# Sums of squares on ScalarE in place of VectorE's maximum for the scale of expert weights

### What does this kernel compute?

```python
x = x + gat(layernorm(x), adj)   # x 128x64x256; softmax over each 64-node graph, then elu
x = x + ffn(layernorm(x))        # 8 experts, each token sent to its best 2
# one expert, of width 512:
h = silu(xt @ w1) * (xt @ w3)
y = y + g[:, None] * (h @ w2)
```

### Which lines change?

The maximum over the weights on VectorE goes. ScalarE squares each matrix (times 2^-32) with a running sum per partition, writing its unneeded output where the high part goes later; the exponent of the scale is derived from the largest of these sums. The squares stand in the odd step, the first two ahead of the attention's exponentials. The high parts move from the odd step to the next even step, and all three low parts stand there behind the second residual. The scale itself moves behind the routing. SyncE's order is unchanged.

```diff
 # SyncE
-                sp.wait_ge(wmax_ready, it + 1)
-                sp.dma_start(wtop.rearrange("a (p m) -> (a p) m", p=P), wmax[:]).then_inc(wtop_stored, 16)
+                sp.wait_ge(wsq_ready, 3 * (it + 1))
+                sp.dma_start(wtop.rearrange("a (p m) -> (a p) m", p=P), wsq[:]).then_inc(wtop_stored, 16)
 # ScalarE
+            def weights_squares(e, m):
+                act.wait_ge(w_loaded, 48 * (e + 1))
+                after(act, wtop_stored, 16 * e)
+                v.activation(wall[:, bass.ds(e * WE + 2 * m * WM, WM)], wst[:, m, :], ACT.Square, scale=2.0 ** -32,
+                             accum_out=wsq[:, m:m + 1]).then_inc(wsq_ready, 1)
...
                     x_turned(front, 1)
+                squared = k % 2 == 1 and k > 1 and here.exists(NG)
+                halved = k % 2 == 0 and back.exists(NG) and not (back.known and back.number == 1)
+                if squared:
+                    weights_squares(here.pair, 0)
+                    weights_squares(here.pair, 1)
+                if halved:
+                    split_weights(back.pair, 0)
+                    split_weights(back.pair, 1)
                 if here.exists(NG):
                     att_exp(here)
                 if front.exists(NG):
                     projected(front, 1)
+                if squared:
+                    weights_squares(here.pair, 2)
+                if halved:
+                    split_weights(back.pair, 2)
...
-                if scaled_here(k) and here.exists(NG):
-                    split_weights(here.pair, 0)
-                    split_weights(here.pair, 1)
-                    split_weights(here.pair, 2)
 # VectorE
-                v.tensor_reduce(wmax[:], wst[:], AX_X, ALU.max, apply_absolute_value=True).then_inc(wmax_ready, 1)
...
-                cw.link(v.tensor_scalar(ebf[:], ebits[:], 27.0 * 2 ** 23, None, ALU.max))
-                v.tensor_scalar(sbits[:, bass.ds(it, 1), :].rearrange("p a b -> p (a b)"), ebf[:], -1.0,
-                                268.0 * 2 ** 23, ALU.mult, ALU.add).then_inc(wscale_ready, 1)
+                cw.link(v.tensor_scalar(ebits[:], ebits[:], 3.0 * 2 ** 23, 0.5, ALU.add, ALU.mult))
+                cw.link(v.tensor_scalar(ebits[:], ebits[:], 0x7F800000, None, ALU.bitwise_and))
+                v.tensor_scalar(sbits[:, bass.ds(it, 1), :].rearrange("p a b -> p (a b)"), ebits[:], -1.0,
+                                174.0 * 2 ** 23, ALU.mult, ALU.add).then_inc(wscale_ready, 1)
...
-                if not odd and ready.exists(NG) and not (ready.known and ready.number == 0):
-                    weights_low(ready.pair, 2)
...
                     residual(back, 1)
+                if not odd and ready.exists(NG) and not (ready.known and ready.number == 0):
+                    for m in range(3):
+                        weights_low(ready.pair, m)
+                if back.exists(NG):
                     stats2(back, 2)
                     stats2(back, 3)
-                if scaled_here(k) and here.exists(NG):
-                    weights_scale(here.pair)
...
                     route(Group(q, k - 3))
                 if scaled_here(k) and here.exists(NG):
-                    weights_low(here.pair, 0)
-                    weights_low(here.pair, 1)
-                if not odd and k > 0 and here.exists(NG):
-                    weights_max(here.pair)
+                    weights_scale(here.pair)
```

More of the change, by code:

```diff
@@ L162, in gat_moe_kernel @@
         wst = sb("wst", [P, 3, WM])
-        wmax = sb("wmax", [P, 3])
-        wmaxa = sb("wmaxa", [P, 3])
+        wsq = sb("wsq", [P, 3])
+        wnorms = sb("wnorms", [P, 3])
         wtops = sb("wtops", [P, P, 3])
@@ L167, in gat_moe_kernel @@
         sbits = sb("sbits", [P, NE, 3], I32)
-        ebf = sb("ebf", [P, 3])
         hsum = sb("hsum", [P, NE])
@@ L337, in gat_moe_kernel @@
         w_loaded = sem("w_loaded")
-        wmax_ready = sem("wmax_ready")
-        wmaxa_ready = sem("wmaxa_ready")
+        wsq_ready = sem("wsq_ready")
+        wnorms_ready = sem("wnorms_ready")
         wtop_stored = sem("wtop_stored")
@@ L435, in load_adj, with spread_wsq @@
                     .then_inc(adj_loaded[g.slot2], 16)
-            def spread_wmax(it):
-                sp.wait_ge(wmax_ready, it + 1)
-                sp.dma_start(wtop.rearrange("a (p m) -> (a p) m", p=P), wmax[:]).then_inc(wtop_stored, 16)
+            def spread_wsq(it):
+                sp.wait_ge(wsq_ready, 3 * (it + 1))
+                sp.dma_start(wtop.rearrange("a (p m) -> (a p) m", p=P), wsq[:]).then_inc(wtop_stored, 16)
                 wait_apart(sp, wtop_stored, 16 * it + 16)
-                after(sp, wmaxa_ready, it)
+                after(sp, wnorms_ready, it)
                 sp.dma_start(wtops[:].rearrange("p q m -> p (q m)"), wtop.to_broadcast([P, P * 3])).then_inc(wtop_loaded, 16)
@@ L460, in step @@
                 if scaled_here(k) and here.exists(NG):
-                    spread_wmax(here.pair)
+                    spread_wsq(here.pair)
                 if k == -1:
@@ L757, in step @@
                     norm2(old, 3)
-                if scaled_here(k) and here.exists(NG):
-                    split_weights(here.pair, 0)
-                    split_weights(here.pair, 1)
-                    split_weights(here.pair, 2)
+                if k == -1:
+                    for m in range(3):
+                        weights_squares(0, m)
+                if k == 0:
+                    split_weights(0, 0)
+                    split_weights(0, 1)
+                    split_weights(0, 2)
             x_turned(Group(0, 0), 0)
@@ L858, in _ @@
             c3, c4, c5, cw = (Chain(dve, chain3, 2), Chain(dve, chain4, 12), Chain(dve, chain5, 5),
-                              Chain(dve, chainw, 2))
+                              Chain(dve, chainw, 3))
             def stats1(g, j):
@@ L1031, in place @@
                 c5.end()
-            def weights_max(it):
-                dve.wait_ge(w_loaded, 48 * (it + 1))
-                after(dve, wtop_stored, 16 * it)
-                v.tensor_reduce(wmax[:], wst[:], AX_X, ALU.max, apply_absolute_value=True).then_inc(wmax_ready, 1)
             def weights_scale(it):
@@ L1041, in weights_scale @@
                 dve.wait_ge(wtop_loaded, 16 * (it + 1))
-                v.tensor_reduce(wmaxa[:], wtops[:].rearrange("p q m -> p m q"), AX_X, ALU.max).then_inc(wmaxa_ready, 1)
-                dve.wait_ge(wmaxa_ready, it + 1)
-                cw.link(v.tensor_scalar(ebits[:], wmaxa[:].bitcast(I32), 0x7F800000, None, ALU.bitwise_and))
-                cw.link(v.tensor_scalar(ebf[:], ebits[:], 27.0 * 2 ** 23, None, ALU.max))
-                v.tensor_scalar(sbits[:, bass.ds(it, 1), :].rearrange("p a b -> p (a b)"), ebf[:], -1.0,
-                                268.0 * 2 ** 23, ALU.mult, ALU.add).then_inc(wscale_ready, 1)
+                v.tensor_reduce(wnorms[:], wtops[:].rearrange("p q m -> p m q"), AX_X, ALU.max).then_inc(wnorms_ready, 1)
+                dve.wait_ge(wnorms_ready, it + 1)
+                cw.link(v.tensor_scalar(ebits[:], wnorms[:].bitcast(I32), 0x7F800000, None, ALU.bitwise_and))
+                cw.link(v.tensor_scalar(ebits[:], ebits[:], 3.0 * 2 ** 23, 0.5, ALU.add, ALU.mult))
+                cw.link(v.tensor_scalar(ebits[:], ebits[:], 0x7F800000, None, ALU.bitwise_and))
+                v.tensor_scalar(sbits[:, bass.ds(it, 1), :].rearrange("p a b -> p (a b)"), ebits[:], -1.0,
+                                174.0 * 2 ** 23, ALU.mult, ALU.add).then_inc(wscale_ready, 1)
                 cw.end()
@@ L1084, in step @@
                     weights_low(0, 2)
-                ready = Group(q, k - 2)
-                if not odd and ready.exists(NG) and not (ready.known and ready.number == 0):
-                    weights_low(ready.pair, 2)
                 if here.exists(NG):
@@ L1100, in step @@
                     residual(back, 1)
+                ready = Group(q, k - 2)
+                if not odd and ready.exists(NG) and not (ready.known and ready.number == 0):
+                    for m in range(3):
+                        weights_low(ready.pair, m)
+                if back.exists(NG):
                     stats2(back, 2)
                     stats2(back, 3)
-                if scaled_here(k) and here.exists(NG):
-                    weights_scale(here.pair)
                 norm_variances(after_next, back)
@@ L1107, in step @@
                     score_columns()
-                if k == -1:
-                    weights_max(0)
                 if front.exists(NG):
@@ L1114, in step @@
                 if scaled_here(k) and here.exists(NG):
-                    weights_low(here.pair, 0)
-                    weights_low(here.pair, 1)
-                if not odd and k > 0 and here.exists(NG):
-                    weights_max(here.pair)
+                    weights_scale(here.pair)
+                if k == 0:
+                    weights_low(0, 0)
+                    weights_low(0, 1)
```

### What does the profiler show before the change?

How to read it: one execution, slowest core, us unless ns; L and a number is a source line. 1 busy time by engine, 2 the same in 40 slices (tenths; PEclk the granted TensorE clock), 3 DMA queues, 4 the chain that set the end, 5 groups by cost and what they waited for, 6 DMA issues and landing times.

```text
span 891.4 us, 23195 instructions
## 1 busy us (share of the span) xinstructions
PE 797.1 (89%) x6536; PEld 690.9 (78%) x6537; DVE 609.2 (68%) x1695; ACT 371.4 (42%) x744; POOL 505.7 (57%) x505
## 2 busy tenths in 40 slices
PE   7897788898764299999999999999999999899993
PEld 6676666666644299999999899989899898789982
DVE  5899988888988665656666565666476575466652
ACT  2675665664652143333343333333243343333330
POOL 4324878877876744545555454465465454454554
PEclk9999898789875599999999999999999999999997
DMA  6354475385453632323333223233233233233221
GB/s 167 108 169 149 135 252 179 129 256 179 130 186 132 225 105 86 113 75 108 99 89 108 75 82 97 73 106 100 59 106 92 67 111 97 56 113 95 82 66 53
DMA packets 76846, 105.02 MB, mean 118 GB/s; under 512 B 20206, under 2 KB 59246, under 8 KB 76786
## 3 DMA queue, kind: packets, MB, share of 16 engines
q1 hardware_dynamic: 56434, 52.63, 21.2%
q0 software_dynamic: 19776, 50.63, 16.5%
q10 hardware_dynamic: 576, 1.07, 0.3%
HBM read 61.50 MB, written 46.45 MB: 121 GB/s over the span
## 4 chain that ended last, share of the span: by engine, by line
PE 52%; DVE 19%; DMA 13%; issue 9%; POOL 3%; ACT 1%; SPq 1%; DVEq 1%; POOLq 1%; ACTq 0%
PE bank L1463 10%; PE bank L1465 10%; PE bank L1464 10%; PE bank L1490 5%; PE bank L1491 5%; PE bank L1492 5%; DMA wst<-in_L_ffn_W_dram 5%; DMA xs<-out_dram,yidx 4%; DVE wmax L1036 3%; DVE wall L1052 3%; PE bank L1450 3%; DMA out_dram<-xs,yidx 2%; DVE uu L918 2%; POOL disp L589 1%; DVE x1s L921 1%
## 5 line engine op out<-in xcount | busy, mean ns | idle before, releaser
L1463 PE MATMUL bank<-rows,wall 128*128 128x256 f16 (+1 forms) x1136 | 299.2, 268 | 3.5 <-DVE xs L1235 3.5
L1464 PE MATMUL bank<-rows,wall 128*128 128x256 f16 (+1 forms) x1136 | 299.1, 268 | 0.0
L1465 PE MATMUL bank<-rows,wall 128*128 128x256 f16 (+1 forms) x1136 | 299.1, 268 | 0.0
L651 POOL DMA_INDIRECT out_dram<-xs,yidx x128 | 129.4, 1011 | 156.3 <-DVE xs L1251 137.5
L790 ACT ACTIVATE exh<-xs 128x512 f16<-128x512 f32 (+1 forms) x142 | 86.4, 609 | 298.9 <-DVE xs L1235 298.9
L642 POOL DMA_INDIRECT xs<-out_dram,yidx x128 | 135.0, 1055 | 74.8 <-DMA out_dram<-xs,yidx 37.6
L589 POOL DMA_INDIRECT disp<-rows,idx x128 | 134.1, 1048 | 52.6 <-issue 41.9
L1251 DVE SCALAR_TENSOR_TENSOR xs<-bank,gate,xs 128x256 f32<-128x256 f32 (+1 forms) x142 | 66.0, 469 | 127.0 <-DMA xs<-out_dram,yidx 104.2
L1490 PE MATMUL bank<-wall,exh 128*128 x540 | 147.3, 273 | 0.5
L1491 PE MATMUL bank<-wall,exh 128*128 x540 | 147.3, 273 | 0.0
L1492 PE MATMUL bank<-wall,uu 128*128 x540 | 147.2, 273 | 0.0
(11 more groups left out here) (206 smaller groups left out, 1179.9 us busy)
## 6 DMA issues: line engine op xcount, KB each, us to landing
wst<-in_L_ffn_W_dram SPq DMA_DIRECT2D x24, 512.0 KB
x1s<-disp SPq DMA_DIRECT2D x36, 260.0 KB, 2.9
xs<-in_x_dram SPq DMA_DIRECT2D x16, 512.0 KB, 4.9
out_dram<-x1s SPq DMA_DIRECT2D x16, 512.0 KB, 5.4
whs<-disp SPq DMA_DIRECT2D x28, 260.0 KB
adjs<-in_adj_dram SPq DMA_DIRECT2D x16, 128.0 KB, 5.2
disp<-rows,idx POOLq DMA_INDIRECT x128, 4.3
xs<-out_dram,yidx POOLq DMA_INDIRECT x128, 2.8
```

The source lines that it names most:

```text
L651: v.indirect_dma_start(out_rows, bass.IndirectOffsetOnAxis(ap=tokens_of(t)[:, j:j + 1], axis=0), yr[t % 2][:, j, :], None, bounds_check=T - 1,
L1463: v.matmul(dst, hi, xh[:, k, :], start=(k == 0), stop=False)
L1464: v.matmul(dst, hi, xl[:, k, :], start=False, stop=False)
L1465: last = v.matmul(dst, lo, xh[:, k, :], start=False, stop=(k == KD - 1))
```

### How long did it take before?

| what | value |
| --- | --- |
| median time, three runs (range) | 895.38 us (893.37 to 896.79) |
| profiled execution, its time / its span | 893.17 us / 891.4 us |
| busy share of the span: PE, DVE, ACT, POOL | 89%, 68%, 42%, 57% |
| 117.17 to 150.22 us, one pair (33.05 us), busy: PE, DVE, ACT, POOL | 27.95, 29.67, 20.40, 26.60 us |
| 150.22 to 184.44 us, the next pair (34.22 us), busy: PE, DVE, ACT, POOL | 29.61, 29.83, 20.20, 27.63 us |
| POOL in the pair from 117.17 us: idle between indirect transfers | 5.1 us |
| first rows of an expert land, second stage starts | 306.8 us |

### What did the forecast say?

VectorE and GpSimd were taken to bound the first 300 us together, through the transfers; 2 us twice and 4 us five times, less some 2 us in the tail, made 22 us, so 917 us, between 899 and 936.

### Faster or slower?

Run time went up by 4.2%.

| | before | after |
| --- | --- | --- |
| median time, four runs (range) | 894.38 us (892.01 to 896.79) | 932.42 us (931.0 to 936.59) |
| ratio to before, 95% interval | | 1.0421 (1.039 to 1.0452) |
| span of the profiled execution | 891.4 us | 931.3 us |
| scores of the 6th group start | 87.40 us | 91.03 us |
| scores of the 16th (last) group start | 254.14 us | 286.42 us |

The kernel is slower by 38 us. The two spans differ by 39.9 us: 3.6 arise before the 6th group's scores, 28.7 in the ten steps from there to the 16th's, 3.6 from there to the first expert matmul, and 4.0 in the second stage.

What follows compares the result with a forecast made beforehand.

Steps and rivals of the forecast that it cites:

- The transfers come late: First 300 us: weights load starts near 183.7 us instead of 176.5, lands near 192; x and adjacency land near 193 us.
- VectorE and GpSimd bound the stretch together, through what the transfers deliver to them: First 300 us, 33 to 34 us a pair: VectorE busy 29.8 us, GpSimd 26.6 to 27.6 and nearly full with gaps.
- The squares ahead of the exponentials: Odd step on ScalarE: the exponentials stand behind two squares that wait for the weights; no separate size given.
- The sum: Seven weights loads, five with full dispatch: 2 us twice and 4 us five times, less some 2 us: 22 us.
- GpSimd's loop: First 300 us: the penalty waits for the adjacency, then 13 us to the powers; 37 to 39 us a pair.
- The ends: Outside the five full-dispatch loads: 2 us lost at each of two loads, some 2 us gained in the tail.
- The tail: End of the first stage: some 2 us gained, taken off the summed loss.
- The expert stage: Second stage, after the first 300 us: its time stays as before.

### Why was the prediction right on the outcome, and short on its size?

Forecast were 917 us and a range of 899 to 936; measured were 932.42 us, a loss of 38 us where 22 were forecast. The main cause of the loss is the place of the three low parts: VectorE makes them in one piece of 3.7 us in the middle of the even step, where before two stood at the odd step's end and one earlier in the even step. That move alone, made in the kernel before without any square on ScalarE, took it to 933.74 us (one run), so it suffices for a loss of this size. In the changed kernel, taking away both effects of the move told below gave back 17 of the 38 us; what the rest hangs on is open.

What the move does in the changed kernel is twofold, and only half of it was forecast:

- **The transfers come late (forecast, and seen).** The prediction had the weights load start some 7 us later, and x and the adjacency behind it about 7 us after VectorE needs x. In the trace after, VectorE waits 6.08 us for x in an odd step and GpSimd 6.12 us for the adjacency. x was issued 0.3 us behind the last weights transfer; the weights' first reader started at 171.30 us and that of x at 173.05 us, 8.0 us after its issue. From 80 to 300 us x took 7.6 us from issue to landing (the median), and 5.0 us in the run that issued it ahead of the weights. The Trainium skill, "DMA: Bandwidth & Descriptors", section "Queues, rings and completion order", says that on each DMA engine one ring's descriptors are taken in ring order; these times fit that, but engines shared by both transfers would give them too.
- **The diagonal comes late (missed).** The same 3.7 us stand ahead of the diagonal. From it a chain goes over TensorE's next matmuls, ScalarE's copies and the exponentials back to VectorE, some 10 us in an odd step. Before, VectorE's maximum over the weights (3.35 us) stood between the diagonal and the next step and covered part of that chain: from 80 to 300 us ScalarE's exponentials waited 27.5 us for VectorE's score maximum. After, nothing stands there and they waited 4.0 us. The matmuls waited 13.7 us for the diagonal where they had waited 0.9.

The two run side by side, so taking one away gains little. With a second place for the loaded weights, which lets them go out early, the wait for x was gone and the time was still 928.45 us: VectorE waited 36.1 us for the exponentials instead. With that and the low parts behind the diagonal it was 915.67 us. In the ten steps from the 6th to the 16th group's scores, of 28.7 us lost, the early load gave back 8.3 and the new place another 8.9.

That the time fell into the range owes something to luck: the forecast drew its loss from the late transfers, and without VectorE's wait for x the loss was still 31 us.

Point by point:

- **"VectorE and GpSimd bound the stretch together, through what the transfers deliver to them."** This is the step that failed: the transfers were one of two chains. With the weights issued behind x and the adjacency, and all else left, VectorE's wait for x was gone and the kernel took 935.15 us. GpSimd's wait for the adjacency went from the odd steps to the even ones, with 27.7 us against 30.2 from 80 to 300 us. So with the transfers in order another chain, that behind the late diagonal, holds the step.
- **The squares ahead of the exponentials.** The prediction named them as a wait. In one odd step of the trace after, at 174.49 us, the exponentials waited 1.00 us for VectorE's score maximum, the squares being done. Moving the squares behind them left the kernel with the second staging place at 927.79 us, since the spread of the sums then came later; the ten steps became 2.5 us shorter.
- **The sum.** GpSimd's loop was put at 37 to 39 us a pair; the five pairs took 38.25, 38.26, 42.01, 37.21 and 39.75 us, on average 39.10 against 33.35 before. The sum took 4 us for each of five, near the lower end of its own loop, where 5.75 were measured, and so 28.7 us in all instead of 20. Of these, 5.1 are a longer gap at the start of the loop's second pass (6.25 us against 1.12), for which the sum had no term.
- **The ends.** For the first two loads 4 us were forecast and 3.6 measured, but that agreement is luck: the loss stands whole already at the 2nd group's scores (35.38 us against 31.20), where the first expert's low parts end 4.2 us later than before, since its scale comes later. The tail was to give 2 us back and cost 3.6: in the chain that ended last, the last pair's scale and high parts stand ahead of ScalarE's copies of x1 for the routing. The expert stage was to stay and took 4.0 us longer, which no run explains; the ranges of the runs are about 5 us wide.

The windows of three pairs of the kernel after (duration, busy time of PE, PEld, DVE, ACT and POOL, granted clock):

```profile
84.20:122.45 38.25, 30.72 (x157) 24.09 (x157) 27.73 (x86) 23.81 (x56) 25.34 (x25) 0.82 0.57 167
122.45:160.71 38.26, 29.97 (x153) 22.94 (x152) 26.86 (x86) 22.80 (x55) 25.58 (x26) 0.81 0.55 165
160.71:202.72 42.01, 34.81 (x155) 26.58 (x154) 26.58 (x86) 22.95 (x54) 24.93 (x25) 0.73 0.53 153
```

VectorE's busy time fell by 3 us a pair, as a maximum of 3.35 us promised, and no engine comes near to full any more: VectorE, the fullest before at 29.55 of 33.35 us, is busy 26.48 of 39.10. So the stretch reads as one bound by latency, where before it was bound by work.

Not settled is what keeps the best variant (the second staging place, with the low parts behind the diagonal), at 915.67 us, 20.6 us above the kernel before. By the profiles, spans 24.3 us apart, 5.2 lie ahead of the 6th group, 11.5 in the ten steps and 7.6 behind them. In the ten steps the gap at the loop's second pass takes 6.8 us, against 1.12 before. In even steps two high parts (2.19 us) stand ahead of the exponentials, for which VectorE waits some 14 us there from 80 to 300 us; no run moved them. Making TensorE busier in this variant with added matmuls raised its granted clock from 0.77 to 0.91 between 80 and 280 us and didn't shorten the steps (181.2 us for the ten against 178.2), but it added work of its own, so the clock's share isn't priced.

### What carries over to other kernels?

When work moves in an engine's order, list everything that stands behind its new place, transfers that another engine issues included, and ask what covered the latency at the old place: the work at a step's end here was the cover of a chain over three engines. Two chains of nearly equal length hide each other, so an experiment that takes one away and gains nothing doesn't clear it; look where the wait went, and take both away. A forecast that finds one new wait should price the engine that waits next before it sums.

### What did the runs show of the hardware?

At the start of the loop's second pass VectorE in the kernel after lost 6.25 us in a gap for which the profile shows no releaser ("issue"), where the kernel before lost 1.12 us. VectorE's timeline there:

```profile
186.74 0.17 DVE L1063 TENSOR_SCALAR sbits<-ebits 128x3 int32 x1
...
193.16 0.42 DVE L905 TENSOR_TENSOR ee<-bank,whs 128x256 f32<-128x256 f32 x1 [6.25 <-issue]
```

The DMA view of the kernel after has no packet on the instruction queue from 186 to 190 us, when the 16 engines carry x, the adjacency, the store of x1 and the scatter, and these from 190 to 191 us (queue, packets, MB, share of 16 engines):

```profile
q14 instruction: 2, 0.02, 8.6%
```

In the kernel before, two such packets pass between 168 and 170 us, ahead of the scores at 171.46 us. So the instructions of the loop's next pass seem to come late where data transfers fill the DMA engines; that is read from the times alone and was not tried. The Trainium skill, "Runtime: NRT & Kernel Launch", section "Instruction fetch mechanics", says that a taken branch to instructions outside the pages held forces a DMA fetch of the target before execution can go on; a loop's return is such a branch, and the two packets some 3 us ahead of the gap's end fit that, though no run here tests it. The same gap took 6.7 us with the second staging place, 6.8 us with the low parts behind the diagonal as well, and 4.2 and 4.3 us in the two runs with the weights issued behind x; it did not appear in the kernel before with the late low parts alone.
